# Tile pipelines over 25 tiles: the next tile's turn ahead of this one's product

### Which function is being tuned?

```python
# layer 0
h    = relu(mean_nbr(xn) @ w1_l.T + xn @ w1_r.T + b1)          # p1 adds the first product
x    = x + mean_nbr(h) @ w2_l.T + h @ w2_r.T + b2 + mix @ Wproj.T + bproj   # j0: 768 wide, one product
gate = softmax(layernorm(x) @ gate_w + gate_b); x = x + experts(...)        # r0: 256 -> 16
# layer 1
xl, xr = xn @ Wl0, xn @ Wr0                                    # p2: 256 -> 2 x 130
xl, xr = relu(gat) @ Wl1, relu(gat) @ Wr1                      # p4: 128 -> 2 x 258
gate = softmax(layernorm(x) @ gate_w + gate_b); x = x + experts(...)        # r1: 256 -> 8
```

### Which lines change?

The helper loops over pairs of tiles, eleven passes, and the last three tiles stand behind the loop. On TensorE the transposes of tile k+1 come ahead of the product of tile k. On VectorE the row of tile k+2 is written before tile k is taken. On ScalarE the copy of tile k+1 comes before the take of tile k. The slots stay two, and now alternate across pass ends too. One counter for VectorE's chained steps becomes two (filling and taking), with the links named for each. The helper `uses` goes away.

```diff
...
-    rows_ready, turned_s, copied, product, act_done, dve_done, chain = (
-        s(name + "_" + w) for w in ("rows", "turned", "copied", "product", "act", "dve", "chain"))
+    rows_ready, turned_s, copied, product, act_done, dve_done, filling, taking = (
+        s(name + "_" + w) for w in ("rows", "turned", "copied", "product", "act", "dve", "filling", "taking"))
     stored = [s(f"{name}_stored{n}") for n in range(2)]
     padded, aimed = s(name + "_padded"), s(name + "_aimed")
-    steps = [(u, u % 2) for u in range(UN)]
-    made = lambda i, u: i * UN + u + 1 + UN
-    free = lambda i, u: i * UN + u + 1 + UN - back(u, 2, UN)
+    links_fill, links_take = links
+    done = lambda k: k + 1 + 2
     with ExitStack() as x:
         row = x.enter_context(nc.sbuf_tensor(name + "_row", [P, 2, kin * P], F32))
         rowT = x.enter_context(nc.sbuf_tensor(name + "_rowT", [P, 2, kin * P], F32))
-        where = x.enter_context(nc.sbuf_tensor(name + "_where", [P, UN], I32))
+        where = x.enter_context(nc.sbuf_tensor(name + "_where", [P, 2], I32))
         ps_t = x.enter_context(nc.psum_tensor(name + "_ps_t", [P, 2, 512 * -(-kin // 4)], F32))
         ps = [x.enter_context(nc.psum_tensor(f"{name}_ps{n}", [P, 512], F32)) for n in range(2 * len(parts))]
         block = x.enter_context(nc.Block())
         bank = lambda slot: (lambda n: ps[slot * len(parts) + n])
 
+        def tiles(eng, step):
+
+            with eng.Fori(0, T // 2 - 1) as j:
+                for slot in range(2):
+                    step(2 * j + slot, slot, j, T)
+            for k in range(T // 2 * 2 - 2, T):
+                step(k, k % 2, k // 2, T - 1 - k)
+
         @block.vector
         def _(ve):
-            ve.sem_inc(rows_ready, UN)
-            ve.sem_inc(dve_done, UN)
-            with ve.Fori(0, T // UN) as i:
-                lk = link(ve, chain, i, links * UN)
-
-                def take(u):
-                    ve.wait_ge(product, made(i, u))
-                    if store and not take_act:
-                        before, per = uses(u, 2, UN)
-                        ve.wait_ge(stored[u % 2], (i * per + before + 1) * 16)
-                        take_dve(i * UN + u, bank(u % 2), lk, u % 2).then_inc(dve_done, 1)
-                    else:
-                        take_dve(i * UN + u, bank(u % 2), lk).then_inc(dve_done, 1)
-
-                for u, slot in steps:
-                    ve.wait_ge(turned_s, free(i, u))
-                    fill(row[:, slot, :], i * UN + u, lk).then_inc(rows_ready, 1)
-                    if u:
-                        take(u - 1)
-                take(UN - 1)
-                assert lk.count[0] == links * UN, lk.count
+            ve.sem_inc(rows_ready, 2)
+            ve.sem_inc(dve_done, 2)
+
+            def put(k, slot):
+                ve.wait_ge(turned_s, done(k) - 2)
+                fill(row[:, slot, :], k, link(ve, filling, k, links_fill)).then_inc(rows_ready, 1)
+
+            def step(k, slot, j, after):
+                if after >= 2:
+                    put(k + 2, slot)
+                ve.wait_ge(product, done(k))
+                lk = link(ve, taking, k, links_take)
+                if store and not take_act:
+                    ve.wait_ge(stored[slot], (j + 1) * 16)
+                    take_dve(k, bank(slot), lk, slot).then_inc(dve_done, 1)
+                else:
+                    take_dve(k, bank(slot), lk).then_inc(dve_done, 1)
+
+            put(0, 0)
+            put(1, 1)
+            tiles(ve, step)
 
         @block.tensor
         def _(pe):
-            pe.sem_inc(turned_s, UN)
-            pe.sem_inc(product, UN)
-            with pe.Fori(0, T // UN) as i:
-                for u, slot in steps:
-                    pe.wait_ge(rows_ready, made(i, u))
-                    pe.wait_ge(copied, free(i, u))
+            pe.sem_inc(turned_s, 2)
+            pe.sem_inc(product, 2)
+
+            def turn(k, slot):
+                pe.wait_ge(rows_ready, done(k))
+                pe.wait_ge(copied, done(k) - 2)
+                for b in range(kin):
+                    last = nc.tensor.transpose(ps_t[:, slot, b * P:(b + 1) * P], row[:, slot, b * P:(b + 1) * P], c.ident[:])
+                last.then_inc(turned_s, 1)
+
+            def step(k, slot, j, after):
+                if after >= 1:
+                    turn(k + 1, 1 - slot)
+                pe.wait_ge(copied, done(k))
+                if take_act:
+                    pe.wait_ge(act_done, done(k) - 2)
+                pe.wait_ge(dve_done, done(k) - 2)
+                for m, (col, w) in enumerate(parts):
                     for b in range(kin):
-                        last = nc.tensor.transpose(ps_t[:, slot, b * P:(b + 1) * P], row[:, slot, b * P:(b + 1) * P], c.ident[:])
-                    last.then_inc(turned_s, 1)
-                    pe.wait_ge(copied, made(i, u))
-                    if take_act:
-                        pe.wait_ge(act_done, free(i, u))
-                    pe.wait_ge(dve_done, free(i, u))
-                    for m, (col, w) in enumerate(parts):
-                        for b in range(kin):
-                            last = nc.tensor.matmul(bank(slot)(m)[:, 0:w], rowT[:, slot, b * P:(b + 1) * P],
-                                                    weight[:, b, col:col + w], start=(b == 0), stop=(b == kin - 1))
-                    last.then_inc(product, 1)
+                        last = nc.tensor.matmul(bank(slot)(m)[:, 0:w], rowT[:, slot, b * P:(b + 1) * P],
+                                                weight[:, b, col:col + w], start=(b == 0), stop=(b == kin - 1))
+                last.then_inc(product, 1)
+
+            turn(0, 0)
+            tiles(pe, step)
 
         @block.scalar
         def _(ac):
-            ac.sem_inc(copied, UN)
-            ac.sem_inc(act_done, UN)
-            with ac.Fori(0, T // UN) as i:
-                def take(u):
-                    ac.wait_ge(product, made(i, u))
+            ac.sem_inc(copied, 2)
+            ac.sem_inc(act_done, 2)
+
+            def copy(k, slot):
+                ac.wait_ge(turned_s, done(k))
+                ac.wait_ge(product, done(k) - 2)
+                nc.scalar.copy(rowT[:, slot, :], ps_t[:, slot, 0:kin * P]).then_inc(copied, 1)
+
+            def step(k, slot, j, after):
+                if after >= 1:
+                    copy(k + 1, 1 - slot)
+                if take_act:
+                    ac.wait_ge(product, done(k))
                     if store:
-                        before, per = uses(u, 2, UN)
-                        ac.wait_ge(stored[u % 2], (i * per + before + 1) * 16)
-                    take_act(i * UN + u, bank(u % 2), u % 2).then_inc(act_done, 1)
-
-                for u, slot in steps:
-                    ac.wait_ge(turned_s, made(i, u))
-                    ac.wait_ge(product, free(i, u))
-                    nc.scalar.copy(rowT[:, slot, :], ps_t[:, slot, 0:kin * P]).then_inc(copied, 1)
-                    if u and take_act:
-                        take(u - 1)
-                if take_act:
-                    take(UN - 1)
+                        ac.wait_ge(stored[slot], (j + 1) * 16)
+                    take_act(k, bank(slot), slot).then_inc(act_done, 1)
+
+            copy(0, 0)
+            tiles(ac, step)
 
         if store:
             @block.gpsimd
@@ -677,16 +686,18 @@
                 pool.wait_ge(padded, 1 + len(low))
                 for slot in range(2):
                     nc.gpsimd.dma_start(dram[ZROW + slot:ZROW + slot + 1, :], pad[:]).then_inc(stored[slot], 16)
-                with pool.Fori(0, T // UN) as i:
-                    for u, slot in steps:
-                        pool.wait_ge(act_done if take_act else dve_done, made(i, u))
-                        nc.gpsimd.tensor_copy(where[:, u:u + 1], tile_col(c.nid, i * UN + u)).then_inc(aimed, 1)
-                        pool.wait_ge(aimed, i * UN + u + 1)
-                        settle(pool, c)
-                        nc.gpsimd.indirect_dma_start(dram, bass.IndirectOffsetOnAxis(ap=where[:, u:u + 1], axis=0),
-                                                     out[:, slot, :], None).then_inc(stored[slot], 16)
+
+                def step(k, slot, j, after):
+                    pool.wait_ge(act_done if take_act else dve_done, done(k))
+                    nc.gpsimd.tensor_copy(where[:, slot:slot + 1], tile_col(c.nid, k)).then_inc(aimed, 1)
+                    pool.wait_ge(aimed, k + 1)
+                    settle(pool, c)
+                    nc.gpsimd.indirect_dma_start(dram, bass.IndirectOffsetOnAxis(ap=where[:, slot:slot + 1], axis=0),
+                                                 out[:, slot, :], None).then_inc(stored[slot], 16)
+
+                tiles(pool, step)
                 for slot in range(2):
-                    pool.wait_ge(stored[slot], 16 * (1 + T // UN * uses(slot, 2, UN)[1]))
+                    pool.wait_ge(stored[slot], 16 * (1 + (T + 1 - slot) // 2))
...
```

(22 more changed lines are left out.)

### What does the profiler show before the change?

How to read it: one execution, slowest core, us unless ns; L and a number is a source line. 1 busy time by engine, 2 the same in 40 slices (tenths; PEclk the granted TensorE clock), 3 DMA queues, 4 the chain that set the end, 5 groups by cost and what they waited for, 6 DMA issues and landing times. The chain is left out here.

```text
span 4623.1 us, 61255 instructions
## 1 busy us (share of the span) xinstructions
PE 2729.1 (59%) x12706; PEld 2298.9 (50%) x12706; DVE 2198.9 (48%) x8788; ACT 1064.0 (23%) x3826; POOL 2424.0 (52%) x2443
## 2 busy tenths in 40 slices
PE   0158888447999982634994545553425555533584
PEld 0037777327999981524994433443313334322473
DVE  4456666434344443330224357777546676772122
ACT  0001111002222220100110134443414444430231
POOL 2557777746666664013110277777447777732323
PEclk9556666565555555856997567555567776765797
DMA  7433333323323333003454022222214333320444
GB/s 187 99 77 91 92 91 91 99 55 87 82 79 83 78 88 65 0 16 113 151 186 140 18 55 54 46 55 53 42 51 97 99 99 98 98 41 31 135 137 136
DMA packets 256626, 392.53 MB, mean 85 GB/s; under 512 B 94092, under 2 KB 172962, under 8 KB 256512
## 3 DMA queue, kind: packets, MB, share of 16 engines
q0 software_dynamic: 104928, 271.85, 22.8%
q1 hardware_dynamic: 88714, 73.40, 5.4%
q10 hardware_dynamic: 62870, 46.17, 4.0%
HBM read 331.09 MB, written 60.12 MB: 85 GB/s over the span
## 5 line engine op out<-in xcount | busy, mean ns | idle before, releaser
L2141 PE MATMUL g_ps<-g_scaled,ident 128*128 128x132 f32 (+1 forms) x1920 | 601.5, 483 | 689.1 <-ACT g_scaled L2127 689.0
L2141 PEld LDWEIGHTS g_ps<-g_scaled,ident 128*128 128x128 f32 x1920 | 447.5, 287 | 858.6 <-ACT g_scaled L2127 595.0
L794 POOL DMA_INDIRECT sage_rows<-table_y,sage_idx x480 | 493.2, 1027 | 253.4 <-issue 139.9
L794 POOL DMA_INDIRECT sage_rows<-table_x,sage_idx x480 | 502.0, 1046 | 205.6 <-issue 135.6
L2051 POOL DMA_INDIRECT g_rows<-table_g,g_idx x480 | 511.2, 1065 | 183.8 <-issue 145.3
L2051 POOL DMA_INDIRECT g_rows<-table_l,g_idx x480 | 479.7, 999 | 186.7 <-issue 142.3
L2127 ACT ACTIVATE g_scaled<-g_rows,g_weight 128x66 f32<-128x66 f32 (+1 forms) x1920 | 535.1, 361 | 0.1
L1124 PEld LDWEIGHTS qf_y<-mix,qf_featT 128*128 128x128 f32 (+1 forms) x2000 | 448.2, 333 | 0.0
L1124 PE MATMUL qf_y<-mix,qf_featT 128*128 128x33 f32 (+1 forms) x2000 | 435.2, 390 | 0.0
L1042 PE MATMUL kf_m<-pj_v,kf_feat 128*128 128x33 f32 (+1 forms) x2000 | 362.0, 350 | 75.2 <-DVE kf_feat L870 74.8
L1042 PEld LDWEIGHTS kf_m<-pj_v,kf_feat 128*128 128x128 f32 (+1 forms) x2000 | 352.8, 277 | 99.7 <-DVE kf_feat L870 86.8
(11 more groups left out here) (485 smaller groups left out, 3951.4 us busy)
## 6 DMA issues: line engine op xcount, KB each, us to landing
e_wi<-in_L_ffn_w_dram SPq DMA_DIRECT2D x52, 512.0 KB, 4.5
e_xin<-sorted ACTq DMA_DIRECT2D x116, 129.0 KB, 2.1
e_wo<-in_L_ffn_w_dram SPq DMA_DIRECT2D x26, 512.0 KB, 4.2
e_wi<-in_L_ffn_W_dram SPq DMA_DIRECT2D x17, 512.0 KB
e_wo<-in_L_ffn_W_dram SPq DMA_DIRECT2D x17, 512.0 KB, 3.9
sorted<-clear_zero ACTq DMA_DIRECT2D x1, 8448.0 KB
sage_rows<-table_x,sage_idx POOLq DMA_INDIRECT x480
sage_rows<-table_y,sage_idx POOLq DMA_INDIRECT x480, 2.8
```

What stands on the lines that cost most here:

```text
L794: nc.gpsimd.indirect_dma_start(rows_[:, q % SAGE_RING, u, :], None, table, bass.IndirectOffsetOnAxis(ap=idx[:, q // 4, k:k + 1], axis=0)). ...
L2141: last = nc.tensor.matmul(ps[k % BANKS][:, 0:W], c.ident[:], scaled[:, k % 2, u, :], start=(u == 0), stop=(u == GROUP - 1))
```

### What were the times without the change?

| what | value |
|---|---|
| median of three runs | 4629.51 us |
| profiled execution, its span | 4625.79 us, 4623.1 us |
| TensorE, VectorE, GpSimd busy | 59%, 48%, 52% of the span |
| granted TensorE clock, mean | 0.661 of full |
| stages p1, j0, r0 (stretches of the trace) | 79.5, 130, 57 us |
| stages p2, p4, r1 | 82.5, 71, 57 us |

### What happened to the run time?

Faster: a run takes 3.2% less time than it did.

The changed kernel takes 4489.26 us (median of four runs, 4480.51 to 4496.21) beside 4637.43 us for the kernel before on the same chip (median of four runs; the first three gave the 4629.51 us above): a ratio of 0.9678, 95% interval 0.9649 to 0.9706, some 148 us faster.

What follows compares the result with a forecast made beforehand. The prediction took six projection stages in line between barriers, 477 us with no engine busy throughout, as the bound; their savings summed to minus 101 us, 15 us were given back, giving 4543 us, range 4505 to 4580.

Steps and rivals of the forecast that it cites:

- The path: Six projection stages, together 477 us, stand one after another between barriers, so what one saves comes off the end.
- Join: Join stage: 2.86 us of product and 0.82 us of turning a tile, 96 us instead of 130; minus 34 us.
- Router products: Both router product stages: TensorE's 39.30 us stay, with 4 us of ends 43 instead of 57 each; minus 28 us together.
- p2: Projection stage p2: 57.71 us of TensorE plus some 9 us of ends and uneven clock; minus 15 us.
- p1 and p4: Projection stages p1 and p4: the store sets the pace, 2.2 us a tile in p1; minus 16 and 8 us.
- 15 us given back for pass ends and uneven stores: All six stages: extra pass ends and uneven landing of stores take back 15 us of the saving.
- The rival that every pass end empties the pipeline: Six stages, seven more interruptions at some 2.6 us each: about 109 us added, 4638 us; chance of slower 0.02.

### Why the prediction had the direction right and the size wrong

The forecast was 4543 us, range 4505 to 4580, and the kernel took 4489.26. The main cause of the gain is that TensorE no longer stands still between a tile's turn (its transposes) and its product: it turns the next tile while ScalarE copies this one, and the rows it needs lie ready. With TensorE's order alone put back, the kernel took 4585.16 us instead of 4489.26, 95.9 us more. With VectorE writing rows one tile ahead instead of two, and all else as changed, it took 4682.81 us, more than the 4637.21 of the kernel before in the same runs: the turn ahead needs the early rows. With everything changed but a drain every five tiles, it took 4547.84 us, so going on across pass ends is worth 58.6 us. The two losses, 95.9 and 58.6, add up to 154.5 us beside the 148 that the change gave, so they are close to the whole. Stage by stage they fit less well, because the granted clock of TensorE moved too: p1 lost 18.2 and 10.7 us of a gain of 16.2, and p2 5.5 and 6.7 of a gain of 23.6, and in the sum the two misses cancel. ScalarE's new order was not put back by itself.

Point by point, with each stage from its first row to its last take or store:

- **The path.** The prediction said that the six stages stand one after another and that what they save comes off the end. Right: they shrank by 147.4 us in the two traces, and the medians differ by 148 (the two profiled spans by 130.0, as two gathering loops that the change leaves alone were 20.1 us longer in the trace after).
- **Join, minus 34 us forecast, minus 47.4 measured.** The step that failed took a product's row of 2.86 us and a turn's row of 0.82 us and added them to 3.68 us a tile. Each length holds an end that the next row runs under; back to back the tile took 3.25 us (the turn rows start at 1842.33 and 1845.58). 25 x (3.68 - 3.25) = 10.8 of the 13.4 us that were missing. Another 1.5 lie in the 130 us taken as the stage's length before: the stretch read ends at 1953.0, its last take starts at 1954.9.
- **Router products, minus 28 us for both forecast, minus 52.0 measured.** The same step in its worst form: TensorE's busy time before, 39.30 us, was taken as a floor. The clock stayed at 0.50, as the prediction said (why it stays there no run shows), and the stretch still fell to 31.5 us, with 30.41 busy: a turn's row of 0.69 us and a product's of 0.87 are 1.56 when added, and back to back a tile took 1.2 us, so the busy time of separate short runs counts each run's end. The weight loads were the better floor: 28.87 us busy before, 29.91 after. The Trainium skill says this of the trace in "Perfetto Trace Analysis", section "Identifying the Most-Contended Engine": matmul busy share is no good measure of how near TensorE is to its limit, since matmuls are pipelined, and the weight loads' busy share is to be read instead, beside the arithmetic done as a share of the peak. By that rule the two products would have come to some 29 us each, an estimate from the 28.87 us of weight loads before, and a few for the ends; the trace agrees with 31.5 and 31.4.
- **p2, minus 15 us forecast, minus 23.6 measured.** Its 57.71 us of TensorE were taken as fixed. They fell to 36.99, while the granted clock rose from 0.60 to 0.88; now ScalarE waits for stores in 14 of 25 tiles. Neither putting TensorE's order back (60.4 us at a clock of 0.79) nor draining every five tiles (61.6, also at 0.79) brought the 78.5 us back, so here the two parts of the change are not additive; what of the rest is clock and what is order was not separated.
- **p1 and p4, minus 16 and 8 us forecast, minus 16.2 and 8.2 measured.** The reading that the store sets the pace was right: in p1 VectorE waits for a store in 22 tiles, and one slot's takes lie 4.48 us apart, beside the 4.43 read in the kernel before. But it held only with a condition that the forecast does not have, and that p1 met it was luck: the 4.43 us were read where the granted clock was 1.00 (the stretch 1000 to 1015), and the changed stage ran at 0.87. With TensorE's order put back p1 ran at 0.52, waited for no store and took 77.8 us, more than the 75.8 before.
- **15 us given back for pass ends and uneven stores: not seen in the time.** Written out as 25 tiles without a loop, the kernel took 4490.34 us beside 4489.26; in that trace the six stages add up to 5.3 us less, so at most a third of the 15 can be pass ends. Uneven stores were not tested by themselves, but p1 and p4 saved what was forecast without such a term. The rival that every pass end empties the pipeline fell with it: TensorE goes on across the end, as two router tiles of 2.39 us in all, a pass end among them, show.

Together the missing terms are 13.4 + 24.0 + 8.6 + 15 = 61 us, about the distance between the forecast saving of 86 us, against the median of 4629.51 us that it started from, and the 148 us measured.

### What carries over to other kernels?

Where one engine hands a tile to another and gets it back (turn, copy, product), put the next tile's first part ahead of this tile's second, and check at once that what feeds the first part is also early enough: with rows written one tile ahead instead of two the new order was slower than the old. Size such a change by start-to-start times of uninterrupted rows or by the weight loads' busy time, not by adding up TensorE's rows from a trace in which they stand apart. If two slots are drained at every pass end, count that as a cost of its own; here it was 58.6 of 148 us, in the join a wait and then a product at a lower clock at each end. Where a stage's clock may move, size it at either level: p1's store set the pace only at the higher one.

### What did the runs show of the hardware that was not expected?

In these runs TensorE's granted clock added to a stage's loss or gain, and its busy share did not tell the clock ahead. In p1 the clock was 0.87 in the changed kernel, with TensorE busy 37.35 of 64 us. With TensorE's order put back it was 0.52, with 62.34 busy of 82, and the stage, which the stores' pace let pass in 59.6 us in the changed kernel, took 77.8; in the kernel before, with more idle time (50.24 busy of 79.5), it was 0.74 and the stage took 75.8. p2 went from 0.60 to 0.79 with either half of the change alone (TensorE's order put back, or the drain every five tiles), and to 0.50 with rows written one tile ahead. The product of a p1 tile in the run with TensorE's order put back lasted 2.08 us at the half clock:

```profile
1010.65 2.08 PE L648 MATMUL p_ps<-p_wt,p_rowT 128*128 128x256 f32 x4 [0.54 <-ACT p_rowT L662]
```

In the kernel before, such a product lasted 2.07 us at the start of the stage and 1.13 later in it (1.2 and 2.4 GHz):

```profile
975.79 2.07 PE L644 MATMUL p_ps<-p_wt,p_rowT 128*128 128x256 f32 x4 [0.54 <-ACT p_rowT L663]
...
981.53 1.13 PE L644 MATMUL p_ps<-p_wt,p_rowT 128*128 128x256 f32 x4 [0.46 <-ACT p_rowT L663]
```

"Perfetto Trace Analysis" of the Trainium skill, section "Matmul Optimizations", says that TensorE scales its power with its utilization, so that matmuls should go back to back in batches. The clocks of this case follow that only in part. p1, p2 and p4 ran at 0.86 to 0.88 in the changed kernel and at 0.50 to 0.52 with rows written one tile ahead. But the join ran at 0.97 with its rows back to back and also with TensorE's order put back, where they stand apart; and p1 ran at a lower clock with TensorE's order put back than in the kernel before, which idled more. Why stays open.
